# Splitting expert 0's weights during attention: half pieces on VectorE instead of whole pieces on GpSimd

### What does this kernel compute?

```python
def _L0_xattn_ref(q, k, v, mask, ...):              # 16 batch rows of 128 tokens, 256 features, 8 heads
    w = jnp.einsum('bidh,bodh->bioh', qp, kp) / scale
    w = jax.nn.softmax(jnp.where(mask[..., None] == 0, -10000000000.0, w), axis=-2)
    return jnp.einsum('bioh,bodh->bidh', w, vp).reshape(b, s_len, D * H) @ Wo + bo

def _L0_ffn_ref(hidden_states, conf_w, ...):
    bids = jax.nn.sigmoid(jnp.einsum('bsh,eh->bse', x, conf_w) + conf_b) * wealth
    top_bids, selected_experts = jax.lax.top_k(bids, 2)
    routing_weights = jax.nn.softmax(top_bids, axis=-1)
    ...
    return jnp.einsum('bsi,hi->bsh', jax.nn.silu(g) * u, dw)      # per expert, weighted and summed

x = x + jnp.tanh(g_xattn[0]) * _L0_xattn_ref(_layernorm(x), ctx_1024, ctx_1024, ...)
x = x + jnp.tanh(g_ffn[0]) * _L0_ffn_ref(_layernorm(x), ...)
```

### What was edited?

GpSimd no longer subtracts anything in the attention stage. In each of steps 5 to 12 ScalarE rounds half a piece (512 columns) where it rounded a whole one in every second step, and VectorE subtracts the same half after it has scaled the queries and keys of row k + 1.

```diff
+    half_hi, half_split = sem("half_hi"), sem("half_split")
+
+    def gu_half(i):
+
+        return [ap[:, i % 2 * (PIECE // 2):(i % 2 + 1) * (PIECE // 2)] for ap in gu_piece(0, i // 2)]
...
# gpsimd
-        def split_piece(i):
-            pool.wait_ge(gu_hi, i + 1)
-            rest_of_piece(pool, gu_piece(0, i), gu_split)
-
...
-            if 5 <= k and k % 2 == 1 and (k - 5) // 2 < GU_PIECES:
-                split_piece((k - 5) // 2)
...
# scalar
+        def round_half(i):
+            src, hi, _ = gu_half(i)
+            act.activation(hi, src, ACT.Copy).then_inc((half_hi, gu_hi)[i % 2], 1)
+
...
-            if 5 <= k and k % 2 == 1 and (k - 5) // 2 < GU_PIECES:
+            if 5 <= k < 5 + 2 * GU_PIECES:
                 if k == 5:
                     act.wait_ge(gu_ld[0], 16)
-                round_piece(act, gu_piece(0, (k - 5) // 2), gu_hi)
+                round_half(k - 5)
...
# vector
+        def split_half(i):
+            ready, done = ((half_hi, half_split), (gu_hi, gu_split))[i % 2]
+            dve.wait_ge(ready, i // 2 + 1)
+            if i % 2 == 1:
+                dve.wait_ge(half_split, i // 2 + 1)
+            src, hi, lo = gu_half(i)
+            dve.tensor_tensor(lo, src, hi.bitcast(F32), ALU.subtract).then_inc(done, 1)
+
...
             if is_row(k + 1):
                 queries_keys(k + 1)
+            if 5 <= k < 5 + 2 * GU_PIECES:
+                split_half(k - 5)
             back[2]()
             front[0]()
```

### Where does the old version spend its time?

How to read it: one execution, slowest core, us unless ns; L and a number is a source line. 1 busy time by engine, 2 the same in 40 slices (tenths; PEclk the granted TensorE clock), 3 DMA queues, 4 the chain that set the end, 5 groups by cost and what they waited for, 6 DMA issues and landing times.

```text
span 550.8 us, 11985 instructions
## 1 busy us (share of the span) xinstructions
PE 503.6 (91%) x3223; PEld 419.3 (76%) x3224; DVE 296.1 (54%) x724; ACT 248.5 (45%) x660; POOL 177.6 (32%) x222
## 2 busy tenths in 40 slices
PE   4999999999419999999999999999999999999990
PEld 2888888887308787888888888887888888888870
DVE  2677888877617968743433333388533334333330
ACT  1567777767316848532323322277332323232320
POOL 6322565533640543512131312216221221213131
PEclk9999999999758999999999999999999999999996
DMA  7563222111248986512111121453212111211111
GB/s 261 189 222 115 96 80 69 60 50 63 85 117 310 334 257 217 158 29 29 28 23 25 29 29 29 129 176 97 29 29 30 29 29 29 29 28 24 25 19 19
DMA packets 27003, 49.86 MB, mean 91 GB/s; under 512 B 3296, under 2 KB 23904, under 8 KB 24928
## 3 DMA queue, kind: packets, MB, share of 16 engines
q1 hardware_dynamic: 17968, 32.18, 17.6%
q0 software_dynamic: 7296, 9.47, 10.4%
q10 hardware_dynamic: 1712, 7.88, 4.1%
HBM read 36.76 MB, written 12.75 MB: 90 GB/s over the span
## 4 chain that ended last, share of the span: by engine, by line
PE 84%; issue 5%; DMA 3%; POOL 2%; DVE 2%; ACT 0%; SPq 0%; DVEq 0%; POOLq 0%; ACTq 0%
PE ps_g L1110 20%; PE ps_u L1110 20%; PE ps_y L1126 13%; PE ps_t L1116 6%; PE ps_y L1125 5%; PE bank L574 3%; PE bank L583 3%; PE bank L606 2%; PE bank L634 2%; PE bank L565 2%; PE ps_s L599 2%; POOL expert_rows L408 2%; PE ps_x L1100 2%; DMA w_rest_s<-in_w_rest 1%; PE ps_s L591 1%
## 5 line engine op out<-in xcount | busy, mean ns | idle before, releaser
L1263 DVE TENSOR_TENSOR act_s<-silu,ps_u 128x512 f32<-128x512 f32 x76 | 52.1, 685 | 167.4 <-ACT silu L1187 167.4
L1187 ACT ACTIVATE silu<-ps_g 128x512 f32<-128x512 f32 x76 | 45.3, 596 | 186.5 <-PE ps_u L1110 186.5
L1126 PE MATMUL ps_y<-w_dn,a_hi 128*128 (+1 forms) x312 | 117.8, 406 | 1.0 <-DVE y_ring L1274 1.0
L1336 POOL CAST ids<-meta 128x1 int32 x39 | 17.7, 454 | 251.1 <-DVE y_ring L1274 225.6
L1320 POOL DMA_INDIRECT out<-y_out,ids x40 | 69.9, 1748 | 30.4 <-POOL y_out L1337 30.1
L1125 PE MATMUL ps_y<-w_dn,a_lo 128*128 (+1 forms) x273 | 79.6, 292 | 0.0
L1126 PEld LDWEIGHTS ps_y<-w_dn,a_hi 128*128 128x128 f32 x312 | 58.8, 188 | 11.4 <-issue 1.6
L1110 PE MATMUL ps_g<-w_hi,x_hi 128*128 128x512 f32 x152 | 62.4, 410 | 1.9 <-DVE x_lo L1258 1.8
L1110 PE MATMUL ps_u<-w_hi,x_hi 128*128 128x512 f32 x152 | 60.8, 400 | 0.0
L1110 PE MATMUL ps_u<-w_lo,x_hi 128*128 128x512 f32 x152 | 60.7, 399 | 0.0
L1110 PE MATMUL ps_g<-w_hi,x_lo 128*128 128x512 f32 x152 | 60.6, 399 | 0.0
(11 more groups left out here) (155 smaller groups left out, 891.3 us busy)
## 6 DMA issues: line engine op xcount, KB each, us to landing
raw<-in_w_experts SPq DMA_DIRECT2D x8, 2048.0 KB, 8.8
raw<-in_w_experts ACTq DMA_DIRECT2D x7, 1024.0 KB, 5.3
xb<-expert_rows SPq DMA_DIRECT2D x39, 129.0 KB
x_all<-in_x SPq DMA_DIRECT2D x16, 128.0 KB, 4.5
out<-x SPq DMA_DIRECT2D x16, 128.0 KB, 1.7
ctx_s<-in_ctx_t SPq DMA_DIRECT2D x15, 128.0 KB, 2.8
expert_rows<-pad_rows SPq DMA_DIRECT2D x8, 129.0 KB, 2.8
mask_s<-in_mask SPq DMA_DIRECT2D x8, 128.0 KB, 2.2
```

The source lines that it names most:

```text
L1126: ins = pe.matmul(ps_y2[:, :], a_hi[c][:, n, :], w, start=(k == 0), stop=(k == KI - 1))
L1187: act.activation(silu[c][:, :], ps_g[c][:, :], ACT.Silu).then_inc(silu_ok, 1)
L1263: dve.tensor_tensor(act_s[c][:, :], silu[c][:, :], ps_u[c][:, :], ALU.mult).then_inc(act_ok, 1)
```

### How fast was the old version?

| | |
|---|---|
| time, median of 3 (lowest to highest) | 550.72 us (549.81 to 550.76) |
| the profiled execution's own time | 552.48 us |
| its span | 550.8 us |
| busy over the span: TensorE, VectorE, ScalarE, GpSimd | 91%, 54%, 45%, 32% |
| first score product of step 5; of step 13 | 52.40 us; 117.37 us |
| last token scatter of the attention stage issued | 154.94 us |
| first gate product of the expert stage | 164.10 us |
| subtraction of a whole piece, GpSimd; VectorE in the expert stage | 2.36 us; 1.21 us |
| VectorE operation on 128x512 float32 (`a_lo`), mean | 0.68 us |
| rounding of a whole piece, ScalarE | 1.05 us |
| ScalarE copy of 128x512 float32 (`pr_t`) | 0.60 us |

### What was predicted before the run?

The prediction took TensorE to set the pace in the attention stage. From 550.7 us it took 3.6 for the removed hold and added 0.5 for the half pieces: 547.6 us, range 546.6 to 549.3.

### What happened to the run time?

The edit saved 0.53% of the run time.

| | before | after |
|---|---|---|
| time, median of 6 | 550.64 us | 548.27 us |
| lowest to highest | 549.81 to 551.77 us | 546.83 to 549.06 us |
| ratio, 95% interval | | 0.9947 (0.9929 to 0.9964) |
| span of the profiled execution | 550.8 us | 547.3 us |
| first score product of step 5 to that of step 13 | 64.97 us | 61.67 us |

The kernel is faster by 0.53%, between 0.36% and 0.71%. That is 2.9 us of 550.64 (2.0 to 3.9); the two medians differ by 2.4 us, which lies inside that interval. The eight steps that the change touches are 3.30 us shorter in the trace, and the span is 3.5 us shorter. The rest of the gain is not a second effect: the first score product of all comes 0.15 us earlier (16.57 for 16.72 us), and from the first gate product of the expert stage to the end it is 386.6 us where it was 386.7.

A forecast was written before the change was run, and what follows sets the result against it.

The forecast's parts named there:

- TensorE bounds the attention steps, and the hold costs 0.89 us in each of four: Attention steps 5, 7, 9 and 11: without GpSimd's hold on VectorE's normalisation, all fall to step 8's length, 4 x 0.89 = 3.6 us.
- Each half piece lets about 0.1 us through: VectorE, ahead of the residual: about 0.65 us per half piece against 0.62 us slack; eight steps lose 0.8 us at most, likelier 0.5.
- ScalarE's half rounding fits into waiting time: ScalarE in the attention steps: one half piece added per step, about 0.6 us, which fits into waiting time.
- The gain reaches the end whole: Behind the attention stage: scatters and the first expert's load only follow, so the gain should arrive whole.
- The sum: Whole kernel: 550.7 us before, less 3.6 gained, plus 0.5 let through by the half pieces, gives 547.6 us.
- The strongest way to the other side: VectorE's list, dense from the residual on: all 0.65 us reaches TensorE in eight steps, 5.2 us against 3.6 gained, giving 552.3 us.

### Why was the prediction right, and where two of its terms were off?

The main cause of the measured gain is that VectorE is no longer held by GpSimd. In the kernel before, each of four steps had a VectorE normalisation that took 2.46 to 2.51 us beside GpSimd's subtraction of a whole weight piece and mostly 0.41 us elsewhere; the attention product behind it came late, and TensorE, which is busy for the rest of these steps, stood idle for 0.65 to 0.70 us. After the change the normalisation takes 0.41 us in these steps, that wait is gone, and the eight steps are 3.30 us shorter. Adding to the kernel after nothing but a GpSimd subtraction whose result nobody reads put 3.93 us back into those steps, and the time returned to that of before (552.06 us, ratio to before 1.0011, 0.9992 to 1.0031).

The Trainium skill, page "SBUF — State Buffer", section "Who interferes with whom", describes this as an exclusive lock on a pair of ports that VectorE and GpSimd share: a VectorE operation wants the pair when it runs in a two-port mode, which a one-input `tensor_scalar` like this normalisation can enter, or when it has two SBUF inputs while GpSimd reads SBUF, and the second to come blocks until the first is done. The traces agree in three places: beside a GpSimd subtraction the one-input normalisation was held (2.48 us), the same arithmetic written with two SBUF inputs was held too (2.61 us), and the attention product `att_t`, with one of its two inputs in PSUM, was not (0.42 us). No trace names the mode in which an operation ran; the runs show which operations were held and for how long, not the ports.

Point by point:

- **TensorE bounds the attention steps, and the hold costs 0.89 us in each of four: 3.6 us.** Right in mechanism, a little too large. I took step 8's 7.68 us as the floor for the odd steps. The floor of the odd steps (5, 7, 9, 11) is 7.73 us, with TensorE busy throughout; they carry the small slot products of the routing, which even steps do not have and which are the likely reason. The term measured 4 x 0.83 = 3.3 us, of which 2.7 us were idle time of TensorE.
- **Each half piece lets about 0.1 us through, at most 0.8 us in all and likelier 0.5.** This term was mis-sized: it measured nothing, as the even steps, which had no split before, still last 7.68 or 7.69 us. The half piece took 0.68 us, as estimated, but in step 8 the residual moved back by only about 0.34 us against the end of the output projection. It used to start 0.04 us behind that projection and now starts 0.38 us behind: the next operation in VectorE's list starts 0.60 us after the half piece, and about 0.25 us of that fell into waits that stood ahead of the residual. Of a slack of 0.62 us, 0.27 is left.
- **ScalarE's half rounding fits into waiting time.** Right: it took 0.62 us, and ScalarE still waits 0.85 us for TensorE after it in each of the eight steps. Even with whole roundings of 1.05 us kept, and only the engine of the subtraction changed, the odd steps fell to 8.03 us.
- **The gain reaches the end whole.** Right: 3.30 us in the steps, 3.5 us in the span. The last scatter of the attention stage was issued at 151.48 us for 154.94, and the expert stage is as long as it was.
- **The sum.** 3.6 - 0.5 = 3.1 us was forecast; the steps gave 3.3 - 0.0 = 3.3 us. The two errors partly cancel, which is luck. The measured median is 548.27 us where 547.6 was predicted. By the ratio the gain is 2.9 us (2.0 to 3.9), which holds both sums, so the timed executions cannot tell them apart; the steps of the trace do.
- **The strongest way to the other side, all of 0.65 us reaching TensorE in all eight steps.** It did not come, but the margin was thin. With whole pieces of 1.22 us on VectorE in the same place, the residual ended 0.15 us before TensorE's transposes and each odd step was 0.30 us longer than with halves. The kernel took 549.54 us (ratio 0.9961, 0.9944 to 0.9977). By the traces the halving is worth 1.19 us of the 3.30; the timed executions do not separate the two kernels.

### What carries over to other kernels?

When a VectorE operation takes several times its usual length in some steps and ends just after a long GpSimd operation, suspect a hold; look for such pairs in the timeline, since the busy time counts the hold as work and hides it (VectorE 7.88 us of step 7 before, 7.00 after). Work that looks free on a lightly loaded GpSimd can cost TensorE time, and the price goes by what stands behind the held operation: with the half pieces of the kernel after put back on GpSimd, the odd steps lost nothing and the even ones 0.79 to 1.15 us, and the kernel took 551.64 us, the time of before (ratio 1.0001, 0.9984 to 1.0017). When such work moves to VectorE, cut it so that a piece fits the slack of the next operation that TensorE waits for: here 0.68 us cost TensorE nothing, and 1.22 us cost it 0.30 us a step.

### What did the runs show of the hardware that was not expected?

- A very small operation can be held as well as a large one. With the half pieces of the kernel after put back on GpSimd, a 128x16 VectorE operation that takes 0.17 us elsewhere took 1.96 us in steps 8 and 10.
- In step 8 that operation started at 79.61 us, 0.64 us before the recorded start of GpSimd's subtraction (80.25 us), and still did not end until it was over (81.57 against 81.54 us). GpSimd was issuing a scatter in between. In the kernel before, the same operation beside such a scatter, with no subtraction queued behind it, took 0.17 us (the two lines below). Whether a subtraction that is queued already holds VectorE off, or GpSimd's spans are recorded late, stays open.

```profile
81.34 0.96 POOL L408 DMA_INDIRECT expert_rows<-rows,pos  x1 [0.30 <-issue]
...
81.50 0.17 DVE L787 TENSOR_SCALAR bids<-ez 128x16 f32<-128x16 f32 x1
```

- VectorE seems to delay GpSimd too; no run was made to test it. In the kernel after, two scatter issues that started 0.04 and 0.14 us after a half piece of VectorE's took 1.48 and 1.38 us, and one that started 0.17 us before such a piece took 0.96. It cost nothing here, as GpSimd had waits of over 1.6 us. From the timeline after:

```profile
79.67 0.68 DVE L901 TENSOR_TENSOR w_lo<-raw,w_hi 128x512 fp32r<-128x512 f32 x1
79.81 1.38 POOL L409 DMA_INDIRECT expert_rows<-rows,pos  x1 [0.30 <-issue]
...
94.92 0.96 POOL L409 DMA_INDIRECT expert_rows<-rows,pos  x1 [0.30 <-issue]
95.09 0.68 DVE L901 TENSOR_TENSOR w_lo<-raw,w_hi 128x512 fp32r<-128x512 f32 x1
```
